# Who makes the second layer's input integers in a gated cross-attention block with a ternary feed-forward

## The diff under test

GpSimd's `hidden_integers` makes both halves for tiles 0, 1 and 2 and the first half alone for tile 3. VectorE's `hidden_factors` makes the second half for tile 3 alone. The semaphore that TensorE waits on counts accordingly.

```diff
                 def hidden_rows(t, half):
 
-                    pe.wait_ge(s_zq[half], t + 1)
+                    if half == 1 and t == NT - 1:
+                        pe.wait_ge(s_zq[1], 1)
+                    else:
+                        pe.wait_ge(s_zq[0], 2 * t + half + 1)
...
                 def hidden_integers(t):
 
                     pool.wait_ge(s_qz, 4 * (t + 1))
-                    pool.tensor_scalar(z[t][:, 0:HF], z[t][:, 0:HF], lane(f2["mul"], t), ROUND_F16, ALU.mult,
-                                       ALU.add).then_inc(s_zq[0], 1)
+                    for half in range(1 if t == NT - 1 else 2):
+                        cols = slice(HF * half, HF * half + HF)
+                        pool.tensor_scalar(z[t][:, cols], z[t][:, cols], lane(f2["mul"], t), ROUND_F16, ALU.mult,
+                                           ALU.add).then_inc(s_zq[0], 1)
...
                     step.then(dve.tensor_scalar(mul, rec, QMAX, rms, ALU.mult, ALU.mult))
-                    dve.tensor_scalar(z[t][:, HF:F], z[t][:, HF:F], mul, ROUND_F16, ALU.mult,
-                                      ALU.add).then_inc(s_zq[1], 1)
+                    if t == NT - 1:
+                        dve.tensor_scalar(z[t][:, HF:F], z[t][:, HF:F], mul, ROUND_F16, ALU.mult,
+                                          ALU.add).then_inc(s_zq[1], 1)
                     dve.tensor_scalar(dq, clip, dq2_row[:, 0:1], 1.0 / QMAX, ALU.mult, ALU.mult).then_inc(s_dq2, 1)
```

## The computation

```
def act_quant(x):
    scale = 127.0 / clip(max(abs(x), axis=-1), 1e-05)
    return clip(round(x * scale), -128.0, 127.0) / scale

def bitlinear158(x, w, b):
    return einsum('bsd,od->bso', act_quant(rms_norm(x)), weight_quant(w)) + b

h = silu(bitlinear158(x, w1, b1))          # 512 -> 2048
h = gelu(h, approximate=False)
h = layer_norm(h, ln_g, ln_b)
return bitlinear158(h, w2, b2)             # 2048 -> 512

x = x + tanh(g_xattn[0]) * xattn(layernorm(x), ctx, pos, ...)
x = x + tanh(g_ffn[0]) * ffn(layernorm(x), ...)
```

## The kernel as it stood

| | before |
|---|---|
| median of 3 runs | 199.23 us (199.07 to 199.41) |
| the profiled execution: its time | 199.3 us |
| its span on the profiled core | 197.5 us (the cores: 194.0 to 197.5) |
| TensorE matmuls busy | 163.2 us (83%) |
| VectorE busy | 130.6 us (66%) |
| ScalarE busy | 122.4 us (62%) |
| GpSimd busy | 91.8 us (46%) |
| chain that ended last, by engine | PE 43%, DVE 18%, ACT 13%, POOL 13%, issue 9%, DMA 2% |

### Its profile

One profiled execution on the slowest core, in us unless ns is written; L12 is line 12 of the kernel. 1 busy time (PEld: TensorE's weight loads), 2 busy tenths in 40 slices (PEclk: granted clock), 3 DMA queues, 4 the chain that ended last, 5 costly groups with the idle time before them and its releaser, 6 DMA issues.

```text
span 197.5 us, 3562 instructions; the slowest of 8 cores (194.0 to 197.5 us)
## 1 busy us (share of the span) xinstructions
PE 163.2 (83%) x1373; PEld 93.6 (47%) x1373; DVE 130.6 (66%) x244; ACT 122.4 (62%) x143; POOL 91.8 (46%) x120
## 2 busy tenths in 40 slices
PE   0189899897989999796997699999949984958993
PEld 0133357755445554354574344455612544545771
DVE  4893936792569976893598426479894048989521
ACT  2070459289765864867895756999993299806020
POOL 3500870069805857968439706313876033171220
PEclk9999999999999999999999999999975799997999
DMA  6997997999100000000006150000000001010101
GB/s 125 267 311 258 355 295 94 280 337 382 76 0 0 5 0 3 0 0 3 0 3 206 28 196 0 0 0 3 0 2 0 0 0 56 0 53 0 41 15 53
DMA packets 4328, 17.03 MB, mean 86 GB/s; under 512 B 844, under 2 KB 844, under 8 KB 2776
## 3 DMA queue, kind: packets, MB, share of 16 engines
q1 hardware_dynamic: 4168, 16.80, 27.5%
q10 hardware_dynamic: 144, 0.00, 0.0%
HBM read 15.76 MB, written 1.05 MB: 85 GB/s over the span
## 4 chain that ended last, share of the span: by engine, by line
PE 43%; DVE 18%; ACT 13%; POOL 13%; issue 9%; DMA 2%; POOLq 0%; ACTq 0%; DVEq 0%
PE bank L280 14%; DVE neg_max L1068 6%; PE bank L474 5%; PE bank L506 5%; PE bank L498 4%; ACT stage L727 3%; PE bank L345 3%; POOL rope_mem L899 3%; PE bank L358 2%; ACT xn_mem L744 2%; PE bank L471 2%; PE bank L406 2%; DMA posT<-in_pos 2%; POOL f_rms L873 1%; ACT L727 1%
## 5 line engine op out<-in xcount | busy, mean ns | idle before, releaser
L506 PE MATMUL bank<-identf 128*128 128x128 f32 x206 | 26.5, 280 | 0.0
L704 ACT ACTIVATE pv_mem<-bank,e_scale 128x1024 f32<-128x1024 f32 x16 | 17.8, 1115 | 13.2 <-PE bank L386 13.0
L506 PEld LDWEIGHTS bank<-identf 128*128 128x128 f32 x206 | 24.9, 193 | 1.7 <-issue 0.7
L1068 DVE TENSOR_REDUCE neg_max<-bank 128x8 f32<-128x1024 f32 x16 | 19.6, 1222 | 9.3 <-PE bank L358 9.3
L899 POOL TENSOR_TENSOR rope_mem<-rope_mem 128x512 f32<-128x512 f32 x8 | 10.0, 1274 | 21.9 <-DVE rope_mem L1056 21.9
L280 PE MATMUL bank<-Wq_sb,xT 128*128 128x512 f32 x32 | 18.4, 695 | 1.6 <-ACT xT L677 1.6
L474 PE MATMUL bank<-w1T,xqT 128*128 128x512 bf16 x64 | 19.6, 437 | 0.0
L498 PE MATMUL bank<-w2T,zqT_mem 128*128 128x512 bf16 x64 | 16.1, 406 | 3.5 <-ACT zqT_mem L760 3.5
L280 PE MATMUL bank<-Wkv_sb,cT 128*128 128x512 f32 x32 | 16.8, 620 | 0.8 <-DVE neg_max L1068 0.8
L280 PE MATMUL bank<-Wo_sb,aT 128*128 128x512 f32 x32 | 16.8, 620 | 0.0
L722 ACT ACTIVATE stage<-bank,f_dq 128x512 f32<-128x512 f32 x16 | 10.3, 687 | 8.6 <-PE bank L474 8.6
(11 more groups left out here) (198 smaller groups left out, 363.3 us busy)
## 6 DMA issues: line engine op xcount, KB each, us to landing
stage<-in_w1T SPq DMA_DIRECT2D x4, 1024.0 KB, 16.3
stage<-in_w2T SPq DMA_DIRECT2D x3, 1024.0 KB, 28.8
rows<-in_x SPq DMA_DIRECT2D x4, 256.0 KB, 11.5
Wq_sb<-in_Wq SPq DMA_DIRECT2D x1, 1024.0 KB, 9.0
Wkv_sb<-in_Wkv SPq DMA_DIRECT2D x2, 512.0 KB, 11.6
Wo_sb<-in_Wout SPq DMA_DIRECT2D x1, 1024.0 KB, 25.1
w2T<-in_w2T SPq DMA_DIRECT2D x1, 1024.0 KB, 31.7
stage<-in_ln_g SPq DMA_DIRECT2D x1, 1024.0 KB, 5.6
```

Of the source, the lines that this page charges most:

```text
L506: pe.matmul(where[:, 0:P], identf[:, :], identf[:, :], start=True, stop=True)
L704: act.activation(probs[j % 2], shifted_octet, ACT.Exp, scale=e_scale[:, t:t + 1]).then_inc(s_exp, 1)
L1068: dve.tensor_reduce(neg_max[:, 8 * j:8 * j + 8], score_octet.rearrange("p i (a n) -> p (i a) n", n=P), AX_X, ALU.max, negate=True).then_in ...
```

## Measured

Slower: a run takes 1.9% more time than it did.

The kernel after the change takes 203.18 us (median of 4 runs, 203.08 to 203.38) against 199.32 us before (median of 4, 199.07 to 199.59). The ratio is 1.0189, with a 95% interval of 1.0174 to 1.0204: slower by 3.9 us, where 1.1 us had been forecast. The profiled execution took 203.25 us. Its slowest core, core 0, has a span of 201.5 us. Core 7, which the rows of before show, is shown again here; its span went from 197.5 to 200.5 us.

The account below looks back on a forecast made before the run. Bound by a chain per tile (VectorE factor, integers, TensorE transposes and second layer, VectorE add), not an engine's throughput. Tile 2's product comes 1.1 us later: 199.2 + 1.1 = 200.3 us, range 198.7 to 201.4.

Parts of the forecast that it names:

- tile 2 sets the price and that tiles 0 and 1 are free: Tile 2's product is on the chain; tiles 0 and 1 have slack because TensorE is still at other work.
- a delay of tile 2's product passes to the end at full size: VectorE starts the next tile's factors only after adding tile 2's product, so its delay, put at 1.1 us, reaches the end.
- the engines take turns at the boundaries of instructions: Tile 2: VectorE's first pass gets in between GpSimd's pieces, 177.9 to 179.2; GpSimd's second piece runs 179.2 to 180.2.
- GpSimd comes first, VectorE 0.1 us after it: Tile 2: VectorE reaches tile 3's normalising passes at about 177.0 and waits for GpSimd's first piece, ready at 177.9.
- the sum: Whole kernel: 199.2 + 1.1 = 200.3 us, from tile 2's product starting 1.1 us later.
- Its last step: Tile 2: after GpSimd's second piece, transposes (0.53 us) and filler matmuls put the product at 181.6, 1.1 us later.
- the start without a further wait: Tile 2: both halves there at 179.0 instead of 178.5, yet the product starts about 0.2 us sooner than 180.44.
- the clock adds some tenths: Tile 2: some tenths of a us beyond 200.3 us if TensorE's clock falls in the longer gap.
- 1,024 elements take GpSimd 1.03 us: Tile 2: each GpSimd piece estimated at 1.03 us, both at 2.06 us, from 2,048 elements taking 2.06 us alone.
- The named way to the other side: Tile 2: GpSimd keeps the port for both pieces; product 0.2 to 0.4 us sooner, 198.9 us; faster given 0.12.

## Afterwards

### Why the prediction was wrong

**The main cause.** With VectorE's own half of tile 2's integers gone, VectorE comes to its two normalising passes of tile 3 0.01 us ahead of GpSimd's first piece of tile 2. The two engines hold each other up for whole instructions and take turns, so that each of GpSimd's two pieces (1.12 us alone) waits for a pass (1.28 us alone). GpSimd is done 4.2 us after it begins instead of 1.6 us, TensorE waits for it, and in this stage its granted clock then falls from 1.00 to 0.50 on all eight cores. In the mean of the cores VectorE's add of tile 2's product comes 3.3 us later: 2.1 us are the turns, and 1.2 us are the lower clock, as worked out below. With VectorE made to wait for GpSimd the kernel took 1.0033 times the time before instead of 1.0189. With tile 2 alone changed it took 203.5 us, and with tiles 0 and 1 alone 199.7 us, one run each, beside 203.2 us for the whole change and 199.3 us before.

**That tile 2 sets the price and that tiles 0 and 1 are free: right.** The two kernels that had one part each show it.

**That a delay of tile 2's product passes to the end at full size: right.** From VectorE's add of tile 2's product to that of tile 3's every one of the eight cores took 8.8 us, before the change and after it, so what tile 2's product lost was not caught up by tile 3's.

**That the engines take turns at the boundaries of instructions: right.** In the trace after, the four instructions took 1.28, 2.17, 2.06 and 2.07 us, each from its issue, in alternation. The Trainium skill, "SBUF — State Buffer", section "Who interferes with whom", says that a VectorE instruction with two inputs in SBUF contends with a GpSimd instruction that reads SBUF, and that the order of issue decides who is blocked. The trace agrees with both: the pass has two such inputs, was issued 0.01 us ahead, and held GpSimd up by about 1 us each time.

**That GpSimd comes first, VectorE 0.1 us after it: wrong, and this is the step that failed.** The prediction had GpSimd begin at 176.9, as before, and VectorE come to its passes "at about 177.0" and wait. That arrival is what comes out if VectorE's short operation (`dq`) is started at 176.75 in place of VectorE's half and its whole duration of 0.21 us is added. But the next VectorE instruction does not start at the end of that row. In the trace of before, core 7, the row starts at 177.42 and the passes at 177.55, 0.13 us later:

```profile
176.75 0.75 DVE L1194 TENSOR_SCALAR pv_mem<-pv_mem,f_mul 128x1024 f32<-128x1024 f32 x1
...
177.42 0.21 DVE L1196 TENSOR_SCALAR f_dq<-f_clip,dq_row 128x1 f32<-128x1 f32 x1
```

With 0.13 us the arrival would have been 176.88, just ahead of GpSimd's 176.90. After the change it was the same 0.13 us (177.70 and 177.83): GpSimd begins 0.18 us after the factor is done, VectorE's pass 0.17 us after. What had kept VectorE back before was its own half (0.75 us), which the change took away. With one more tiny VectorE operation put ahead of the passes, VectorE came 0.11 us after GpSimd, and the second piece was done 3.2 us after the first began instead of 4.2 us. The add of tile 2's product then came 1.0 us later than on the cores of before whose clock held (8.25 and 7.23 us after the factor), close to the 1.1 us that the sum had given; two cores show this, and the whole kernel's time in that order was not measured. As far as these cores show, the sum was right for an order that didn't happen. (Its last step is rounded down: from 180.44 to 181.6 are 1.2 us. And with the same time from transposes to product, the start without a further wait would be 0.1 us sooner than 180.44, not 0.2.)

**That the clock adds some tenths: too small.** The row that the prediction started from was itself of a core whose clock had fallen: there the product took 5.04 us, and about 3.6 us on the cores whose clock held. With filler matmuls (nobody reads their results) in TensorE's idle time, GpSimd as slow as in the change, the add of tile 2's product came 9.3 us after the factor on all cores, with the granted clock at 1.00 through the whole stage; in the change it came after 10.9 to 12.1 us, with the clock at 0.50 (1.2 GHz) for part of the stage. Before it was 7.2 us on the five cores whose clock held and 8.8 us on the three whose clock fell. So on a core whose clock holds the turns cost 2.1 us (9.3 less 7.2), and the fallen clock costs another 1.6 to 2.8 us on each core after the change, where before it cost 1.6 us on three cores of eight: in the mean of the cores 1.8 us in place of 0.6. In whole times the ratio goes from 1.0189 to 1.0080 when the clock is held up and the turns stay; the filler also takes away the fall that three cores had before, so this is not the share of the turns alone.

**That 1,024 elements take GpSimd 1.03 us: nearly right.** Alone a piece took 1.12 us. The old 1.60 us was stretched by VectorE's own half. The Trainium skill, "VectorE: DVE Perf Modes", section "Mode 2×_2P — use both read ports for one tensor", has such a single-input float32 operation read through both ports; the trace agrees in that 1,024 elements took VectorE 0.75 us, against 1.28 us for its pass with two inputs, and GpSimd beside it 1.60 us instead of 1.12 us.

**The named way to the other side, GpSimd keeping the port for both pieces, with 198.9 us: it did not happen, and where it was brought about the time was not shorter.** With VectorE made to wait, GpSimd did both pieces in 2.22 us and the kernel was still slower than before by 0.33% (0.18 to 0.49). The product started no sooner (3.6 to 4.4 us after the factor, 3.6 to 4.1 us before), and VectorE's passes and its copy of the second half came later.

What stays open: with VectorE made to wait 0.33% of loss remain, and how they divide between the later copy and the clock (fallen on six cores there, on three before) is not shown. The stage has 3.3 of the 3.9 us; the mean span of the cores grew by no more than that (3.2 us), and the slowest core's by 4.0 us. The slowest core after the change reached tile 2's factor 0.5 us later than the slowest before, at 177.2 instead of 176.7 us, which lies inside the spread of the cores (174.8 to 177.6 us before); nothing ties it to the change.

### What to carry to other kernels

When an instruction leaves an engine, look at what that engine does next: here the removed 0.75 us was also what held VectorE's next two passes behind GpSimd's piece, and without it the two engines met in the worse order. Where two engines hold each other up for whole instructions, list the instructions of both from the common signal on, with starts taken from start to start in the trace and not by adding durations; where the arrivals lie within some tenths of a microsecond, price both orders, or fix the order with a wait; here the wait brought the ratio from 1.0189 to 1.0033, though not below 1. And price a wait of TensorE twice, once as the gap and once at the clock that follows it.

### What the runs showed of the hardware

With VectorE 0.01 us ahead of GpSimd, VectorE went first on all eight cores, in the traces of all three kernels that left it so. Moving VectorE's arrival by 0.12 us changed the time from GpSimd's first start to its last end from 4.2 to 3.2 us. Where both engines had two such instructions to do they alternated, whichever came first: neither GpSimd nor VectorE got two in a row. Alone, a VectorE pass of 1,024 float32 with two inputs took 1.28 us and a GpSimd piece 1.12 us.

TensorE's clock fell to 0.50 after a stretch of 4.8 us in which it had worked for 0.62 us (177.36 to 182.12 on core 7), and it held at 1.00 where fillers left gaps of 1.0 and 0.3 us in the same stretch. Before the change it had also fallen on three cores after an idle time of 3.1 us, while on three others with the same idle time it had not.
